# FP4 gate and up products from raw FP4 values, scaled after the matmul, in a gated cross-attention and feed-forward kernel

### Which function is being tuned?

```python
def _L1_ffn_ref(x, gate_up_packed, gate_up_scales, down_packed, down_scales):
    def _dequant_fp4(packed_i32, scales_f16, group_size):      # group_size = 128
        w = packed_i32.astype(jnp.uint32)
        nib = w[:, :, None] >> shifts & jnp.uint32(15)
        vals = _FP4_LUT[nib.astype(jnp.int32)].reshape(out_f, in_p * 8)
        s = scales_f16.astype(jnp.float32).T                   # one scale per output and 128 inputs
        return vals * jnp.repeat(s, group_size, axis=1)
    w_gu = _dequant_fp4(gate_up_packed, gate_up_scales, GROUP_SIZE)
    w_down = _dequant_fp4(down_packed, down_scales, GROUP_SIZE)
    gate_up = jnp.einsum('bsh,oh->bso', x, w_gu)
    gate, up = (gate_up[..., :I], gate_up[..., I:])
    h = jax.nn.silu(gate) * up
    y = jnp.einsum('bsi,hi->bsh', h, w_down)
    rms = jnp.sqrt(jnp.mean(y * y, axis=-1, keepdims=True) + EPS)
    return y / rms
...
x = x + jnp.tanh(g_xattn[1]) * _L1_xattn_ref(_layernorm(x, axis=-1), ctx_2048, ...)
x = x + jnp.tanh(g_ffn[1]) * _L1_ffn_ref(_layernorm(x, axis=-1), ...)
```

### What was edited?

Gate and up weights stay raw FP4 values, which one part holds in full; the input keeps its two parts. A slice of 128 inputs is now 2 matmuls into a PSUM bank of its own, so a block writes eight banks' worth, in a ring of four (the four old gate and up banks). The scales, one per output feature and slice, are applied when the bank is read. ScalarE copies the even slices out with their scale; VectorE multiplies the odd slices by theirs and adds them; GpSimd adds the two half sums of gate and of up; only then come the SiLU and the product. A block's matmuls go from 24 + 12 to 16 + 12. In the first group the gate and up weights need no scaling and no low part: one ScalarE copy of 1,024 columns takes the place of two scaled chunks with their splits. The down product is as before.

```diff
-    USES = FB + 2
+    USES = FB * 2 * DB + GT
...
+        gu_s16, gu_s = m.sbuf("gate_up_scales_f16", [P, FB * 2 * DB], F16), m.sbuf("gate_up_scales", [P, FB * 2 * DB])
+        G2 = m.sbuf("gate_second_sum", [P, 2, GT * P])
+        V1, V2 = (m.sbuf(f"up_{k}_sum", [P, 2, GT * P]) for k in ("first", "second"))
...
-        pG = [m.psum(f"p3G{i}") for i in range(2)]
-        pU = [m.psum(f"p3U{i}") for i in range(2)]
+        pR = [m.psum(f"p3R{i}") for i in range(4)]
...
+        def ring(use):
+            return pR[use % 4]
+
+        def gu_scale(b, g):
+            return gu_s[:, b * 2 * DB + g:b * 2 * DB + g + 1]
+
+        def value_index(i):
+            return i // BCH
...
             def weights(i):
                 b, c = i // BCH, i % BCH
                 if c == 0:
                     codes(b)
...
+                if c < BCH - 1:
+                    return
+                j = value_index(i)
...
             def hidden(n, slot, b):
-                use = slot * USES + b
+                h = b % 2
+                for k, (g, even) in enumerate(((1, H), (3, G2), (DB + 1, V1), (DB + 3, V2))):
+                    wait_item(dve, even_ready, n, per=FB * DB, of=b * DB + k)
+                    wait_item(dve, group_ready, n, per=FB * 2 * DB, of=b * 2 * DB + g)
+                    dve.scalar_tensor_tensor(out=even[:, h], in0=ring(b * 2 * DB + g)[:], scalar=gu_scale(b, g),
+                                             in1=even[:, h], op0=ALU.mult, op1=ALU.add).then_inc(odd_ready, 1)
+
+            def hidden_2(n, slot, b):
                 h = b % 2
                 wait_item(dve, silu_ready, n, per=FB, of=b)
-                dve.tensor_tensor(H[:, h], H[:, h], pU[use % 2][:], ALU.mult).then_inc(h_ready, 1)
+                wait_item(dve, up_sum, n, per=FB, of=b)
+                dve.tensor_tensor(H[:, h], H[:, h], V1[:, h], ALU.mult).then_inc(h_ready, 1)
                 wait_item(dve, h_hi, n, per=FB, of=b)
                 dve.tensor_tensor(HT[1][:, h], H[:, h], HT[0][:, h].bitcast(F32), ALU.subtract).then_inc(h_lo, 1)
...
                 stages.append((1, first_group(weights, b + AHEAD)))
                 if b in between:
                     stages.append((0, between[b]))
+                stages.append((1, lambda n, slot, b=b: hidden_2(n, slot, b)))
...
+            def add_halves(n, slot, b):
+                h = b % 2
+                wait_item(pool, odd_ready, n, per=FB * DB, of=b * DB + 1)
+                pool.tensor_tensor(H[:, h], H[:, h], G2[:, h], ALU.add).then_inc(gate_sum, 1)
+                wait_item(pool, odd_ready, n, per=FB * DB, of=b * DB + 3)
+                pool.tensor_tensor(V1[:, h], V1[:, h], V2[:, h], ALU.add).then_inc(up_sum, 1)
...
-            def silu(n, slot, b):
-                use = slot * USES + b
+            def evens(n, slot, b):
                 h = b % 2
-                wait_item(act, gu_ready, n, per=FB, of=b)
...
-                act.activation(H[:, h], pG[use % 2][:], ACT.Silu).then_inc(silu_ready, 1)
+                for g, even in ((0, H), (2, G2), (DB, V1), (DB + 2, V2)):
+                    wait_item(act, group_ready, n, per=FB * 2 * DB, of=b * 2 * DB + g)
+                    act.activation(even[:, h], ring(b * 2 * DB + g)[:], ACT.Copy, scale=gu_scale(b, g)).then_inc(even_ready, 1)
+
+            def silu(n, slot, b):
+                h = b % 2
+                wait_item(act, gate_sum, n, per=FB, of=b)
+                act.activation(H[:, h], H[:, h], ACT.Silu).then_inc(silu_ready, 1)
                 wait_item(act, h_ready, n, per=FB, of=b)
...
             def w_hi(i):
-                wait_item(act, value_ready, i)
-                act.activation(Wp[0][:, i * CH:(i + 1) * CH], value[:, i % 2], ACT.Copy).then_inc(whi_ready, 1)
+                b = i // BCH
+                if i % BCH == 0:
+                    wait_item(act, e5_ready, b)
+                    act.activation(Wp[0][:, i * CH:(i + 2) * CH], words[:, b % 2].bitcast(F8E5)[:, 0:2 * CH], ACT.Copy,
+                                   scale=EXP5_UP).then_inc(gu_w_ready, 1)
+                if i % BCH < BCH - 1:
+                    return
...
             def gate_up(n, slot, b):
...
-                if b >= 2:
-                    wait_item(pe, h_ready, n, per=FB, of=b - 2)
-                for bank, up in ((pG[use % 2], 0), (pU[use % 2], 1)):
-                    for g in range(DB):
-                        mm = split_matmul(pe, bank[:], [gate_w(s, g, b, up) for s in (0, 1)],
-                                          [x[:, slot, g] for x in XT], g == 0, g == DB - 1)
-                mm.then_inc(gu_ready, 1)
+                    wait_item(pe, gu_w_ready, b)
+                for g in range(2 * DB):
+
+                    if b or g >= DB:
+                        wait_item(pe, odd_ready if g % 2 else even_ready, n, per=FB * DB,
+                                  of=(b * 2 * DB + g - 4) // 2)
+                    for part in (0, 1):
+                        mm = pe.matmul(ring(b * 2 * DB + g)[:], gate_w(0, g % DB, b, g // DB), XT[part][:, slot, g % DB],
+                                       start=part == 0, stop=part == 1)
+                    mm.then_inc(group_ready, 1)
```

More of the change, by code:

```diff
@@ L947, in fp4_ffn @@
         words_loaded, scales_loaded = m.sems("words_loaded", 2), m.sems("scales_loaded", 2)
+        gu_s_loaded, gu_s_ready = m.sem("gu_s_loaded"), m.sem("gu_s_ready")
+        gu_w_ready = m.sem("gate_up_values_ready")
+        group_ready, even_ready, odd_ready = m.sem("group_product_ready"), m.sem("even_group_scaled"), m.sem("odd_group_added")
+        gate_sum, up_sum = m.sem("gate_summed"), m.sem("up_summed")
         nibble_ready, mid_ready, e5_ready, value_ready = (m.sem(n) for n in ("nibble_ready", "mid_ready", "e5_ready", "value_ready"))
@@ L956, in fp4_ffn @@
         x_turned, x_hi, x_lo = m.sem("x3_turned"), m.sem("x3_hi"), m.sem("x3_lo")
-        gu_ready, silu_ready, h_ready = m.sem("gu3_ready"), m.sem("silu3_ready"), m.sem("h3_ready")
+        silu_ready, h_ready = m.sem("silu3_ready"), m.sem("h3_ready")
         h_hi, h_lo, down_done = m.sem("h3_hi"), m.sem("h3_lo"), m.sem("down3_done")
@@ L971, in down_w @@
         def down_w(part, b):
-            return Wp[part][:, (b + 1) * BLOCK_COLS - D:(b + 1) * BLOCK_COLS]
+            if part:
+                return Wp[1][:, b * D:(b + 1) * D]
+            return Wp[0][:, (b + 1) * BLOCK_COLS - D:(b + 1) * BLOCK_COLS]
+        def ring(use):
[4 more added lines that the diff above has]
+            return i // BCH
         def first_chunks(body, chunks):
@@ L998, in load_words @@
                 if b >= 2:
-                    wait_item(sp, value_ready, b - 2, per=BCH)
+                    wait_item(sp, gu_w_ready, b - 2)
+                    wait_item(sp, value_ready, b - 2)
                 sp.dma_start(words[:, b % 2], io["fp4_packed"][:, b * (BLOCK_COLS // 4):(b + 1) * (BLOCK_COLS // 4)])\
@@ L1003, in load_scales @@
             def load_scales(i):
[L1004 to L1007, removed]
+                if i % BCH < BCH - 1:
+                    return
+                j = value_index(i)
+                if j >= 2:
+                    wait_item(sp, value_ready, j - 2)
+                sp.dma_start(scales[:, j % 2], io["fp4_scales"][0:1, i * CH:(i + 1) * CH].to_broadcast([P, CH]))\
+                    .then_inc(scales_loaded[j % 2], 16)
             def store(n, slot):
@@ L1017, in _ @@
             sp.dma_start(shift[:], io["nibble_shift"]).then_inc(shift_loaded, 16)
+            sp.dma_start(gu_s16[:], io["fp4_gate_up_scales"]).then_inc(gu_s_loaded, 16)
             load_summary(0)
@@ L1059, in weights @@
                     codes(b)
-                wait_slot(dve, scales_loaded[i % 2], i, i, 2)
-                wait_item(dve, wlo_ready, i, back=2)
+                    if b == 0:
+                        dve.wait_ge(gu_s_loaded, 16)
+                        dve.tensor_copy(gu_s[:], gu_s16[:]).then_inc(gu_s_ready, 1)
+                if c < BCH - 1:
+                    return
+                j = value_index(i)
+                wait_slot(dve, scales_loaded[j % 2], j, j, 2)
+                wait_item(dve, wlo_ready, j, back=2)
                 wait_item(dve, e5_ready, b)
-                dve.scalar_tensor_tensor(out=value[:, i % 2], in0=words[:, b % 2].bitcast(F8E5)[:, c * CH:(c + 1) * CH],
-                                         scalar=EXP5_UP, in1=scales[:, i % 2], op0=ALU.mult,
+                dve.scalar_tensor_tensor(out=value[:, j % 2], in0=words[:, b % 2].bitcast(F8E5)[:, c * CH:(c + 1) * CH],
+                                         scalar=EXP5_UP, in1=scales[:, j % 2], op0=ALU.mult,
                                          op1=ALU.mult).then_inc(value_ready, 1)
@@ L1142, in x_part @@
                     wait_item(dve, x_hi, n, per=GT, of=t)
-                    use = (slot - 1) % U * USES + FB + t // 2
-                    bank = (pG, pU)[t % 2][use % 2]
+                    bank = ring(USES - GT + t)
```

(47 more changed lines are left out.)

### Where does the old version spend its time?

One profiled execution on the slowest core, in us unless ns is written; L12 is line 12 of the kernel. 1 busy time (PEld: TensorE's weight loads), 2 busy tenths in 40 slices (PEclk: granted clock), 3 DMA queues, 4 the chain that ended last, 5 costly groups with the idle time before them and its releaser, 6 DMA issues. The chain is left out here.

```text
span 2474.1 us, 28807 instructions
## 1 busy us (share of the span) xinstructions
PE 2177.8 (88%) x9810; PEld 1778.1 (72%) x9810; DVE 1597.0 (65%) x2634; ACT 549.0 (22%) x999; POOL 811.9 (33%) x685
## 2 busy tenths in 40 slices
PE   4565656689999999999999999937899999999998
PEld 3454545468888888888888888825688887888886
DVE  6989997766777767776777677656644444444421
ACT  4444443411111111111111111102222122122121
POOL 4767675633333333333333333323300000000000
PEclk8777777899999999999999999978999999999999
DMA  4243431000000000000000000012111011010000
GB/s 157 94 133 101 131 102 64 18 1 18 18 14 13 17 17 16 10 17 17 17 9 17 17 17 9 9 63 74 46 43 34 9 43 35 9 43 18 17 18 17
DMA packets 56521, 94.25 MB, mean 38 GB/s; under 512 B 4435, under 2 KB 18259, under 8 KB 56420
## 3 DMA queue, kind: packets, MB, share of 16 engines
q1 hardware_dynamic: 56420, 93.05, 11.7%
HBM read 67.84 MB, written 25.20 MB: 38 GB/s over the span
## 5 line engine op out<-in xcount | busy, mean ns | idle before, releaser
L851 POOL TENSOR_TENSOR h_quantised<-h_quantised,rounders 128x512 f32<-128x512 f32 x128 | 165.7, 1295 | 621.9 <-DVE h_quantised L557 621.9
L801 DVE TENSOR_TENSOR h_quantised<-h_quantised,pUp 128x512 f32<-128x512 f32 x128 | 87.7, 685 | 251.6 <-ACT h_quantised L756 251.6
L1152 DVE TENSOR_TENSOR h<-h,p3U 128x512 f32<-128x512 f32 x88 | 60.3, 685 | 273.5 <-ACT h L1231 273.3
L756 ACT ACTIVATE h_quantised<-pGate 128x512 f32<-128x512 f32 x128 | 76.6, 599 | 679.0 <-PE pHT L723 667.3
L111 PE MATMUL pY<-downT_hi,hT_hi 128*128 128x512 f32 x512 | 211.6, 413 | 1.6 <-DVE hT_lo L814 1.6
L111 PE MATMUL pScores<-q_hi,k_hi 128*128 128x512 f32 x128 | 67.2, 525 | 161.0 <-DVE q_lo L399 127.6
L111 PE MATMUL pGate<-gate_upT_hi,xT_hi 128*128 128x512 f32 x512 | 202.9, 396 | 1.5 <-DVE xT_lo L819 1.5
L111 PE MATMUL pY<-downT_hi,hT_lo 128*128 128x512 f32 x512 | 201.1, 393 | 0.0
L111 PE MATMUL pY<-downT_lo,hT_hi 128*128 128x512 f32 x512 | 200.9, 392 | 0.0
L111 PE MATMUL pGate<-gate_upT_lo,xT_hi 128*128 128x512 f32 x512 | 200.2, 391 | 0.0
L111 PE MATMUL pGate<-gate_upT_hi,xT_lo 128*128 128x512 f32 x512 | 200.1, 391 | 0.0
(11 more groups left out here) (172 smaller groups left out, 5381.2 us busy)
## 6 DMA issues: line engine op xcount, KB each, us to landing
x_tiles<-in_x SPq DMA_DIRECT2D x16, 512.0 KB, 3.6
ctx_tiles<-in_ctx SPq DMA_DIRECT2D x16, 512.0 KB, 4.2
ctx_transposed<-in_ctxT SPq DMA_DIRECT2D x16, 512.0 KB, 5.2
w_tiles<-in_gate_up_w SPq DMA_DIRECT2D x16, 512.0 KB, 6.4
x_after_attention<-x_tiles SPq DMA_DIRECT2D x16, 512.0 KB, 7.5
x_tiles<-x_after_attention SPq DMA_DIRECT2D x32, 256.0 KB, 2.7
x_after_mx_ffn<-x_tiles SPq DMA_DIRECT2D x32, 256.0 KB, 2.0
x_groups<-x_after_mx_ffn SPq DMA_DIRECT2D x8, 1024.0 KB, 5.6
```

The lines of the kernel that those rows point to most:

```text
L756: act.activation(V[:, c % 2], pG[c % 2][:], ACT.Silu).then_inc(silu_ready, 1)
L801: dve.tensor_tensor(V_, V_, pU[c % 2][:], ALU.mult).then_inc(h_ready, 1)
L851: pool.tensor_tensor(V_, V_, M[:], ALU.subtract).then_inc(sub, 1)
L1152: dve.tensor_tensor(H[:, h], H[:, h], pU[use % 2][:], ALU.mult).then_inc(h_ready, 1)
```

### How long did it take before?

| | |
|---|---|
| time, median of 3 runs | 2473.95 us |
| profiled execution, span | 2474.1 us |
| TensorE matmul busy | 2177.8 us (88%) |
| VectorE busy | 1597.0 us (65%) |
| ScalarE busy | 549.0 us (22%) |
| GpSimd busy | 811.9 us (33%) |
| VectorE busy in 2258 to 2344 us, one stretch of the FP4 stage | 38.19 of 86 us |
| TensorE busy in the same stretch | 86.00 of 86 us, granted clock 1.00 |

### What was expected?

TensorE was taken to bound the FP4 stage; +18 us for six groups, -11 for the last, +8 for the first and -5 for less unpacking gave about +10 us: 2484 us expected, between 2430 and 2525.

### Did it help?

The kernel now needs 3.2% more time.

The changed kernel takes 2553.74 us (median of 4 runs, 2550.50 to 2554.52) against 2473.93 us, also the median of 4: a ratio of 1.0315, 95% interval 1.0301 to 1.0330, so 79.8 us slower. The profiled executions span 2552.7 and 2474.1 us, 78.6 us apart.

The account below looks back on a forecast made before the run.

Parts of the forecast that it names:

- The bound by TensorE before: FP4 stage before the change: TensorE bounds it, 379 matmuls filling 86 us at full clock, 8.4 us per block of 36.
- Mixing steps charged to the loop: Inside the chain, steps of 2.2 to 3 us hide only 1.4 us: 11 us per group, plus 3 us VectorE stretch.
- The down product and four free banks just cover: After a block's last slice: down product (2.8 us) and four free banks just cover a chain of about 4.3 us.
- 9.3 us at the ends of a group: Between groups: 6.5 us of stall and 2.8 us for blocks 0 and 1, charged to each group.
- 20.5 us saved: Per group of 11 blocks: 28 matmuls instead of 36 per block, 6.5 instead of 8.4 us, save 20.5 us.
- the wait for squares and power: At a group's end: VectorE waits 8 us after the down product, four banks last about 2 us, 6.5 us stall.
- The second block, without a down product: Start of a group: no down product lies between blocks 0 and 1, costing 2.8 us.
- First group +8 us: First group of tokens: unpacking stretches the same chain, +8 us.
- 6 x 3 for the middle groups: Six groups: 20.5 us saved less 14 and 9.3, about 3 us lost in each, +18 us.
- -11 for the last: Last group: it has no mixing steps, so 11 us less.
- -5 for the unpacking ahead of it: Ahead of the first group: less unpacking, 5 us less.
- The rival outcome, most mixing steps fitting into slack: Six groups: most mixing steps fit into slack, keeping some 11 us more each, about 2418 us; chance of faster 0.34.

### Why the direction was right and the size was not

**Main cause, shown.** The change takes 8 of 36 matmuls from a block, so TensorE could do it in 6.54 instead of 8.40 us. But where a block had two reads of PSUM banks it now has eight, with their scalings, and two sums on GpSimd, and they lie on a loop that TensorE waits for. VectorE and ScalarE work through their lists in order, and with four banks TensorE can run four slices ahead. So the fifth slice of a block waits until sum, mixing step, product and high part of the block before are through and ScalarE has then read the first slice; the sixth waits in the same way for VectorE, whose first read stands behind the low part. This loop takes 6.97 us without a mixing step and 8.2 to 10.2 us with one. With the same instructions interleaved for two blocks (reads of block b before product and parts of block b - 1, and a third buffer so that this is possible) the kernel took 2492.3 instead of 2553.7 us: 61.4 of the 79.8 us. In the same order with two buffers, where the reads still had to wait for a low part behind a mixing step, it took 2564.2 us.

Within the loop, leaving out three quarters of the mixing in all groups but the first gave back 99.3 us, and leaving out GpSimd's additions 75.7 us; these overlap and don't add up. Of the additions' 75.7 us, 35 to 52 us came from VectorE steps that stretch beside them, the rest from their time in the chain: made on other tiles, where nobody waits for them, they cost 52.1 us, but there they stretched two more steps; in the changed kernel itself they add 35 us to VectorE's busy time (1855.5 against 1820.3 us).

**The bound by TensorE before, right.** From the third block of a group on every block took 8.40 us, whatever mixing step stood beside it.

**Mixing steps charged to the loop (14 us per group, of which 3 us for VectorE stretched beside GpSimd): right in kind, near in size partly by luck.** A middle group (one of the six between the first and the last of the eight, from last low part to last low part) takes 105.1 us, 15.7 us more than the last one, which has no mixing steps. But the stretch was mis-sized: VectorE is busy for 78.0 us in a middle group (mean of 6), and for 72.9 us without GpSimd's additions, so it is 5.2 us and not 3 (7.2 us by the time of a middle group with the additions made aside, 102.7 us, against 95.5 us without them). The forecast put it on some of the steps by one row, 2.7 to 3.74 us; in the steady groups five of the nine mixing steps are hit, each by about 1 us, and beside a sixth the addition itself grows (3.27 us instead of 1.3). What is left of the 15.7 us for the rest is 8.5 to 10.5 us where 11 us were charged, so the two errors partly cancel.

**"The down product and four free banks just cover" the chain behind a block's last slice, and 9.3 us at the ends of a group: wrong, the largest error.** The last group, without mixing steps, takes 89.4 us. With 20.5 us saved it would have been 94.1 - 20.5 = 73.6 us, so 15.8 us are lost there and not 9.3. Of this, blocks 3 to 11 account for 9 x 0.43 = 3.9 us (6.97 us instead of 6.54; without GpSimd's additions these blocks took 6.54 us). The chain itself was sized right: from the start of the last read to the end of the low part it takes 4.3 us. But the reads belong to the same loop, and they take 3.5 us in a row, because the last two need banks which TensorE refills only after the first two are read. The forecast had no time to spare here and took that for no loss. The other 11.9 us lie at the start of the group. From low part to low part its first block takes 18.5 us instead of the 11.7 us that the saved matmuls would have left; these 6.8 us hold the wait for squares and power, forecast at 6.5 us, and eight matmuls at half clock after it, about 0.43 us apart, which the forecast did not have. The second block, without a down product, takes 8.05 instead of 3.1 us: 4.9 us where 2.8 were forecast. It too takes the time of the loop, and its first eight matmuls after the wait of the fifth slice ran at half clock again; in a kernel with matmuls that add zero in TensorE's waits (none in this block), where the same block ran at full clock, it took 6.98 us.

**First group +8 us: mis-sized, by a cost that the forecast did not have.** From first to last low part it took 121.2 instead of 101.8 us, +19.4. Without GpSimd's additions it took 110.6 us, so more than half of this (10.6 us) is theirs, and made aside they cost nearly as much there (120.0 us). In this group VectorE unpacks weights beside the second addition, and one of the unpacking steps takes about 1 us longer beside it in each block that unpacks. This step in the changed kernel, and in the one without the additions:

```profile
1728.49 1.34 DVE L1072 TENSOR_SCALAR fp_magnitudes<-fp_bytes 128x384 int32<-128x384 int32 x1
```

```profile
1734.10 0.36 DVE L1072 TENSOR_SCALAR fp_magnitudes<-fp_bytes 128x384 int32<-128x384 int32 x1
```

A smaller part is the clock, for which the forecast had no term: TensorE waits 4.2 to 5.2 us in most blocks of this group and is granted half its clock afterwards, for about eight matmuls of 0.43 us spacing per block instead of 0.23. Keeping the engine busy in these waits with matmuls that add zero raised the granted clock in that stretch from 0.76 to 0.97 and took 0.4 to 1.2 us from each of six blocks, 6.1 us in all.

**The sum.** Forecast: 6 x 3 for the middle groups, -11 for the last, +8 for the first, -5 for the unpacking ahead of it, +10 in all. Measured: 6 x 10.8 = +65, -4.8, +19.4, -2.4 (the first low part ends at 1695.2 instead of 1697.6 us), and +1.5 behind the last: +78.7. The loop was the one forecast, and so the direction was right; its length was not, and every term of this sum erred towards a faster kernel. The rival outcome, most mixing steps fitting into slack, was the opposite of what happened: there was no slack, as the 99.3 us for three quarters of the mixing show.

### What carries over to other kernels?

When work moves from a full engine to engines that look idle, draw the loop that one tile makes through their lists, buffers and banks, and compare its length with the full engine's time; busy shares (VectorE had 38 of 86 us) don't tell. If the loop is longer, put the next tile's reads before this tile's tail, and give every buffer on the way one slot more: without the third buffer the same reordering cost 10 us, with it it gave 61 us. Count a tile's reads into the loop along with the chain behind them, and price what work on one engine does to instructions beside it on another. Where a sum says that a chain is "just covered", take that for a loss: here it was 0.43 us in a block without a mixing step.

### What was not expected of the hardware?

**GpSimd additions stretch some of VectorE's instructions and not others.** Beside GpSimd's 128x512 additions, a scalar-tensor-tensor of two SBUF tiles went from 746 to 1002 ns on average over its step, and a tensor-scalar from SBUF from 541 to 780 ns. These means hide that one instruction of a step of four is held up by about 1 us and the others keep their time (744, 1786, 737 and 739 ns in one step of the changed kernel). The reads with one input in PSUM stayed at 0.75 us, and the batch-norm statistics at 0.68 us, with additions and without. The Trainium skill, page "SBUF — State Buffer", section "Who interferes with whom", says that a VectorE instruction with two SBUF inputs, or in a two-port mode, shares a port with a GpSimd instruction that reads SBUF, and that the one which comes second is blocked. The rows agree in which instructions are hit. The block goes the other way too: a GpSimd addition begun beside the 2048-element addition of `x_groups` took 3.27 us:

```profile
2187.78 3.27 POOL L1243 TENSOR_TENSOR up_first_sum<-up_first_sum,up_second_sum 128x512 f32<-128x512 f32 x1 [0.91 <-DVE up_second_sum L1180]
```

**Half the clock was granted after a wait of under 2 us already.** TensorE in the changed kernel, after a wait of 1.75 us:

```profile
2174.65 0.50 PE L1343 MATMUL p3R<-x3T_hi,fp_w_hi 128*128 128x512 f32 x1 [1.75 <-ACT h L1280]
2174.99 0.40 PE L1343 MATMUL p3R<-x3T_lo,fp_w_hi 128*128 128x512 f32 x1
2175.53 0.80 PE L1343 MATMUL p3R<-x3T_hi,fp_w_hi 128*128 128x512 f32 x1
2176.11 0.63 PE L1343 MATMUL p3R<-x3T_lo,fp_w_hi 128*128 128x512 f32 x1
2176.54 0.63 PE L1343 MATMUL p3R<-x3T_hi,fp_w_hi 128*128 128x512 f32 x1
```

The spacing goes from 0.23 to 0.43 us, which is the lower of the two clock levels (1.2 instead of 2.4 GHz). In steady groups before the change no matmul ran so. After it, counting spacings of 0.38 to 0.5 us, 15 to 29 of 308 in each middle group did, and 76 of the 272 recorded in the first between its first and last low part (27 before the change). It does not follow every wait: two blocks earlier, after one of 1.26 us, the spacing came back to 0.23 us. The Trainium skill, page "TensorE: Matmul & The Clock Gate", section "A second HAM failure mode: psum-queue depth-cycling", tells this of another kernel: short pauses between groups of matmuls that cycle through PSUM banks make the clock swing between its two levels. The trace agrees, with a granted clock of 0.95 in steady groups and 0.76 in a stretch of the first.
